# Late V spread over six passes, the first pair's V kept on chip, and side matmuls moved ahead of the products

### What is the reference?

```python
qkv = (x @ w_qkv).reshape(B, L, 3, H, D).transpose(2, 0, 3, 1, 4)   # x is normalised
q, k, v = (qkv[0], qkv[1], qkv[2])
q = _apply_rope(q, cos, sin)
k = _apply_rope(k, cos, sin)
attn = jnp.einsum('bhqd,bhkd->bhqk', q, k) * scale
attn = jax.nn.softmax(attn, axis=-1)
out = jnp.einsum('bhqk,bhkd->bhqd', attn, v)
```

### What does the change do?

Three things change. Late V takes six passes: passes 0 to 3 compute one tile a group for pairs 4 and 5, in eight products of 256 columns where there were eight of 512; passes 4 and 5 compute two tiles a group for pairs 6 and 7, in sixteen of 256 columns. Its stores and the loads of V are put where this needs them, and the weights of the output projection, which take the place of late V's weights, are loaded at pass 6. In the prologue the V of pair 0 is copied from PSUM to its place in `Vb[0]` and never goes through memory; ScalarE copies each tile in two instructions, and the store holds three pairs. In every step the side matmuls stand between the scores and the products with V. Two hunks that only count one more constant (7 to 8) are left out.

```diff
@@ -28,7 +28,12 @@
 NE = E * R // 128
 NTE = 12
 
-VPASS = 4
+VPASS = 6
+
+
+def late_v(h):
+
+    return (4, 1) if h < 4 else (6, 2)

 def third(h, s):
@@ -50,7 +55,7 @@

     b, steps = {}, [[] for _ in range(NIT)]
-    cost = {"C1": 0.28, "C2": 0.2, "T": 0.3, "X": 0.3}
+    cost = {"V": 0.5, "C1": 0.28, "C2": 0.2, "T": 0.3, "X": 0.3}
 
     def put(*name):
         b[name] = len(b)
@@ -93,7 +98,7 @@
             if g:
                 todo.append((("NK", h + 1, g - 1), 1))
             if h < VPASS:
-                todo.append((("V", h, g), 8))
+                todo.append((("V", h, g), 8 * late_v(h)[1]))
             todo.append(third(h, g))
             spread(h, SLOT * g + 1, todo, SLOT - 1, SLOT - 1)
         at(241, h, ("NK", h + 1, NG - 1), 0, 1)
@@ -306,6 +311,10 @@
             mid1 = T2("mid1", [128, NE * 512], BF16)
         xT, mid, xlb = [xT0, xT1], [mid0, mid1], [xl0, xl1]
 
+        def first_tile(h, s):
+
+            return 4 * s + (h if h < 4 else 2 * (h - 4))
+
         def slot(tt):
 
             return tt % 8 if tt < NTE else tt - 4
@@ -350,9 +359,9 @@
 
         def head_cols(t, g, tl):
 
-            o = (g % 2) * 2080
-            return t[:, o:o + 2080].rearrange(
-                "p (h t a x) -> p h t a x", h=4, t=4, a=2)[:, :, tl, :, 0:64]
+            o = (g % 2) * 1560
+            return t[:, o:o + 1560].rearrange(
+                "p (h t a x) -> p h t a x", h=3, t=4, a=2)[:, :, tl, :, 0:64]

@@ -409,31 +418,33 @@
             def v_store(g):
                 e.wait_ge(vev, 4 * (g + 1))
                 e.dma_start(
-                    out=vscr[0:4, :, g * 520:(g + 1) * 520].rearrange(
+                    out=vscr[1:4, :, g * 520:(g + 1) * 520].rearrange(
                         "h p x -> p h x"),
-                    in_=vst[:, (g % 2) * 2080:(g % 2) * 2080 + 2080].rearrange(
-                        "p (h x) -> p h x", h=4)).then_inc(d_vo[g % 2], 16)
+                    in_=vst[:, (g % 2) * 1560:(g % 2) * 1560 + 1560].rearrange(
+                        "p (h x) -> p h x", h=3)).then_inc(d_vo[g % 2], 16)
+
+            stored = [0, 0]
 
             def v_store_late(m):
 
                 h, s = divmod(m, NG)
-                kt = 4 * s + h
+                hp, nt = late_v(h)
+                kt, w = first_tile(h, s), nt * VW
                 e.wait_ge(pr_free, BLK["V", h, s] + 1)
                 e.dma_start(
-                    out=vscr[4:8, :, kt * VW:(kt + 1) * VW].rearrange(
+                    out=vscr[hp:hp + 2, :, kt * VW:kt * VW + w].rearrange(
                         "h p x -> p h x"),
-                    in_=vst2[m % 2].rearrange("p (h x) -> p h x", h=4)
-                    ).then_inc(d_v2[m % 2], 16)
+                    in_=vst2[m % 2][:, 0:2 * w].rearrange(
+                        "p (h x) -> p h x", h=2)).then_inc(d_v2[m % 2], 16)
+                stored[m % 2] += 1
 
             def vb_load(hp, j):
 
                 for i in range(2):
                     if hp < 4:
-                        e.wait_ge(d_vo[i], 16 * (2 * j + 2))
-                    elif hp == 4:
-                        e.wait_ge(d_v2[i], 16 * (24 + 2 * j + 2))
+                        e.wait_ge(d_vo[i], 16 * 8)
                     else:
-                        e.wait_ge(d_v2[i], 16 * 32)
+                        e.wait_ge(d_v2[i], 16 * stored[i])
                 e.dma_start(out=Vb[hp % 2][:, j * 2080:(j + 1) * 2080],
                             in_=vscr[hp, :, j * 2080:(j + 1) * 2080]
                             ).then_inc(d_vb[j], 16)
@@ -460,15 +471,12 @@
                     d_sp[g % 3], 16)
                 if g:
                     v_store(g - 1)
-                if g >= 5 and g % 4 == 1:
-                    vb_load(0, g // 4 - 1)

             for i in range(2):
                 e.wait_ge(d_sp[1 + i], 16 * 5)
                 xg_load(NG + i)
             v_store(NG - 1)
-            vb_load(0, 3)
             e.wait_ge(d_sp[0], 16 * 6)
             for n in range(NG, HP * NG):
                 hp, s = divmod(n, NG)
@@ -478,20 +486,20 @@
                 m = n - NG - 3
                 if 0 <= m < VPASS * NG:
                     v_store_late(m)
-                if s == 6:
-                    if hp == 1:
-                        e.wait_ge(d_vo[0], 16 * 8)
-                        e.wait_ge(d_vo[1], 16 * 8)
-                    else:
+                if s == 6 and hp not in (4, 6):
+                    if hp > 1:
                         e.wait_ge(o_done, STEPS * (hp - 1) + KT)
                         e.wait_ge(pr_done, BLK["C2", hp - 2, 3] + 1)
-                    if hp != VPASS:
-                        for j in range(4):
-                            vb_load(hp, j)
-
-                m -= 1
-                if m // NG == VPASS - 1 and m % 4 == 3:
-                    vb_load(VPASS, m % NG // 4)
+                    for j in range(4):
+                        vb_load(hp, j)
+
+
+                h, j = divmod(m - 1, NG)
+                if h in (3, 5) and j % 4 == 3:
+                    if j == 3:
+                        e.wait_ge(o_done, STEPS * h)
+                        e.wait_ge(pr_done, BLK["C2", h - 1, 3] + 1)
+                    vb_load(h + 1, j // 4)
             for tt in range(NT):
                 if tt < 4:
                     e.wait_ge(pr_free, BLK["E", 2 * tt + 1] + 1)
@@ -509,7 +517,7 @@
             e.memset(cst[:, 1:2], 0.0).then_inc(consts, 1)
             e.memset(ones_bf[:], 1.0).then_inc(consts, 1)
             e.memset(ones2[:], 1.0).then_inc(consts, 1)
-            for t in (vst[:, 0:4160], vst2[0][:], vst2[1][:]):
+            for t in (vst[:, 0:3120], Vb[0][:], vst2[0][:], vst2[1][:]):
                 e.memset(t.rearrange("p (k x) -> p k x", x=65)[:, :, 64:65],
                          1.0).then_inc(consts, 1)
             e.wait_ge(d_x[3], 16)
@@ -730,8 +738,8 @@
 
                 h, r = divmod(J, STEPS)
                 qc, kt = divmod(r, KT)
-                if qc == 0 and kt % 16 == 0:
-                    e.wait_ge(d_vb[kt // 16], 16 * (h + 1))
+                if h and qc == 0 and kt % 16 == 0:
+                    e.wait_ge(d_vb[kt // 16], 16 * h)
                 if J >= NIT - 2:
                     e.wait_ge(exp_done, J + 1)
                 if kt == 0:
@@ -870,11 +878,15 @@
                 elif kind == "V":
                     if h == 0 and name[2] == 0 and lo == 0:
                         e.wait_ge(d_wv1, 16)
+                    kt, col = first_tile(h, name[2]), (late_v(h)[0] - 4) * 128
                     for m in range(lo, hi):
-                        o = m * 512 + h * 128
-                        i = e.matmul(p[:], xg_of(h + 1, name[2])[:, o:o + 128],
-                                     wv1[:, m * 512:(m + 1) * 512],
-                                     start=(m == 0), stop=(m == CH - 1))
+                        t, c = divmod(m, CH)
+                        o = c * 512 + (kt + t) % 4 * 128
+                        i = e.matmul(p[:, t * 256:t * 256 + 256],
+                                     xg_of(h + 1, name[2])[:, o:o + 128],
+                                     wv1[:, c * 512 + col:c * 512 + col + 256],
+                                     start=(c == 0), stop=(c == CH - 1),
+                                     skip_group_check=True)
                 elif kind == "C1":
                     if lo == 0:
                         e.wait_ge(q0_done, h + 1)
@@ -904,14 +916,14 @@
             for J in range(NIT):
                 if J + 2 < NIT:
                     scores(J + 2)
+                for name, lo, hi in SIDE[J]:
+                    side(name, lo, hi)

                 if J % KT == 1:
                     outputs(J - 1)
                 if J % KT:
                     outputs(J)
-                for name, lo, hi in SIDE[J]:
-                    side(name, lo, hi)

             def turn_late(kind, tt):
@@ -1212,11 +1224,16 @@
                 m = NG * h + s
                 p = written("V", h, s)
                 wait_pos(e, d_v2[m % 2], 16 * (m // 2))
-                e.tensor_copy(
-                    vst2[m % 2].rearrange("p (h a x) -> p h a x", h=4, a=2)[
-                        :, :, :, 0:64],
-                    p.rearrange("p (h a x) -> p h a x", h=4, a=2)
-                    ).then_inc(pr_free, 1)
+                nt = late_v(h)[1]
+
+                for t in range(nt):
+                    i = e.tensor_copy(
+                        vst2[m % 2][:, 0:2 * nt * VW].rearrange(
+                            "p (h t a x) -> p h t a x", h=2, t=nt, a=2)[
+                            :, :, t, :, 0:64],
+                        p[:, t * 256:t * 256 + 256].rearrange(
+                            "p (h a x) -> p h a x", h=2, a=2))
+                i.then_inc(pr_free, 1)

             def residual_stats(tt):
@@ -1452,9 +1469,13 @@
                 if tl == 0 and g >= 2:
                     e.wait_ge(d_vo[g % 2], 16 * (g // 2))
                 e.wait_ge(v_mm, v + 1)
+
```

(9 more changed lines are left out.)

### Where does the old version spend its time?

The page is one execution under the profiler, slowest core; times in us unless marked ns, Lnnn a source line. Parts: engine busy times, 40 slices in busy tenths (PEclk is TensorE's granted clock), DMA queues, the critical chain, the costliest instruction groups (busy, mean ns, idle before and its releaser), DMA issues.

```text
span 2521.1 us, 66612 instructions; the slowest of 8 cores (2503.9 to 2521.1 us)
## 1 busy us (share of the span) xinstructions
PE 2276.6 (90%) x25425; PEld 1111.3 (44%) x25425; DVE 761.1 (30%) x1624; ACT 2236.9 (89%) x2284; POOL 488.9 (19%) x394
## 2 busy tenths in 40 slices
PE   4777899999999999999999989999899989899998
PEld 2333344444444444444444444444444444444444
DVE  5776332212222232223222221222112211113335
ACT  2444599999999999999999999999999999999982
POOL 2211131112211121112111311122112211102131
PEclk9999999999999999999999999999999999899999
DMA  7899835433644254424443442224232431301112
GB/s 228 251 263 272 219 109 158 107 99 91 144 110 110 68 167 110 110 64 136 120 119 98 122 160 102 102 76 144 102 104 74 150 111 61 77 10 35 34 61 101
DMA packets 118890, 301.20 MB, mean 119 GB/s; under 512 B 42923, under 2 KB 51245, under 8 KB 101558
## 3 DMA queue, kind: packets, MB, share of 16 engines
q1 hardware_dynamic: 114262, 277.54, 38.0%
q0 software_dynamic: 4320, 19.40, 3.6%
HBM read 265.18 MB, written 42.21 MB: 122 GB/s over the span
## 4 chain that ended last, share of the span: by engine, by line
PE 43%; ACT 36%; issue 10%; DVE 6%; DMA 3%; ACTq 1%; SPq 0%; POOL 0%; DVEq 0%; POOLq 0%
ACT PT L1512 36%; PE O L741 13%; PE S L721 13%; PE PR L608 6%; DMA x<-xb 2%; PE PR L875 2%; DVE bnb L1020 2%; PE VP L653 1%; DVE PT L1037 1%; PE PR L791 1%; PE PR L760 1%; DVE t L1055 1%; ACTq L372 1%; PE PR L617 1%; PE PTX L644 1%
## 5 line engine op out<-in xcount | busy, mean ns | idle before, releaser
L1512 ACT ACTIVATE PT<-S,Mb 128x1024 bf16<-128x1024 f32 x2048 | 2097.9, 1160 | 47.0 <-PE S L724 40.1
L721 PE MATMUL S<-Qb,Kb 64*128 64x512 bf16 x2048 | 790.0, 386 | 114.5 <-ACT PT L1512 89.5
L741 PE MATMUL O<-Vb,PT 128*128 128x65 bf16 x16384 | 864.3, 196 | 5.4 <-DVE oqm L1160 2.7
L741 PEld LDWEIGHTS O<-Vb,PT 128*128 128x128 bf16 x16384 | 619.5, 98 | 474.4 <-issue 474.4
L724 PE MATMUL S<-Qb,Kb 64*128 64x512 bf16 x2048 | 804.4, 393 | 0.0
L524 POOL TENSOR_TENSOR t<-sh,sin 128x512 f32<-128x512 f32 x160 | 204.1, 1275 | 1579.9 <-DVE sh L1052 1557.3
L721 PEld LDWEIGHTS S<-Qb,Kb 64*128 64x128 bf16 x2048 | 189.7, 93 | 641.0 <-issue 620.8
L608 PE MATMUL PR<-xg,wkq 128*128 128x512 bf16 x1280 | 424.8, 385 | 3.6 <-DVE t L1055 2.2
L1052 DVE LOAD_MASK_SELECT sh<-PR x160 | 2.2, 14 | 875.3 <-PE PR L608 875.3
L724 PEld LDWEIGHTS S<-Qb,Kb 64*128 64x128 bf16 x2048 | 189.6, 93 | 0.1
L875 PE MATMUL PR<-wp_s,xg 128*128 128x512 bf16 x512 | 168.8, 380 | 11.9 <-DVE t L1055 11.9
(11 more groups left out here) (153 smaller groups left out, 1124.4 us busy)
## 6 DMA issues: line engine op xcount, KB each, us to landing
xg<-xscr SPq DMA_DIRECT2D x112, 1024.0 KB, 7.7
x<-xb SPq DMA_DIRECT2D x64, 512.0 KB, 11.7
cos<-cosK SPq DMA_DIRECT2D x128, 256.0 KB, 3.8
sin<-sinK SPq DMA_DIRECT2D x128, 256.0 KB, 4.9
Vb<-vscr SPq DMA_DIRECT2D x32, 520.0 KB, 10.0
xscr<-xg SPq DMA_DIRECT2D x16, 1024.0 KB, 11.9
vscr<-Vb SPq DMA_DIRECT2D x16, 520.0 KB, 12.6
vscr<-vst SPq DMA_DIRECT2D x64, 130.0 KB, 6.4
```

Source lines behind the costliest of these rows:

```text
L721: e.matmul(s[:, 0:512], k[0:64, kt * 128:(kt + 1) * 128], q[0:64, qc * 512:(qc + 1) * 512], start=True, stop=True, tile_position=(0, 0))
L741: i = e.matmul(OA[ab][:, j * 65:(j + 1) * 65], PT[J % 4][:, ab * 512 + j * 128: ab * 512 + (j + 1) * 128], Vb[h % 2][:, kt * VW + ab * 65: ...
L1512: e.activation(out=PT[J % 4][:], in_=S[J % 2][:], func=AF.Exp, bias=Mb[h % 2][:, qc:qc + 1], scale=LAM).then_inc(exp_done, 1)
```

### What were the times without the change?

| | before |
|---|---|
| median of 3 runs | 2514.79 us (2511.78 to 2522.61) |
| profiled execution: time / span of its slowest core | 2522.6 / 2521.1 us |
| spans of its cores | 2503.9 to 2521.1 us |
| busy: TensorE / ScalarE / VectorE / GpSimd | 90% / 89% / 30% / 19% |
| chain that ended last: TensorE / ScalarE | 43% / 36% |
| exponentials (PT), 2048 | 2097.9 us busy, 47.0 us idle before them |
| V stores of the prologue / loads of V | 16 / 32, 520 KB each |
| stores of late V | 64 of 130 KB |

### What was predicted before the run?

ScalarE's exponentials were taken to pace the passes, with TensorE just past them where late V is computed, and DMA to be 96% busy in the prologue. 2515 - 6 - 7 - 5 = 2497 us, range 2478 to 2515.

### Did it help?

The kernel now needs 0.68% less time.

The changed kernel takes 2501.93 us (median of 6 runs) against 2519.87 us for the kernel before in the same number of runs; the ratio is 0.9932, with a 95% interval of 0.9909 to 0.9954. The mean span of the eight cores is 2492.3 us after. In the first thirteen the kernel before took 2513.7 us as a mean, so that against them the change is 14 us of the slowest core, and 3 of the 17 us lie between two sets of runs of one kernel. The last 2 us of the 14 are cores that lie closer together.

The account below looks back on a forecast made before the run.

Parts of the forecast that it names:

- the cost of late V is that of a threshold: Passes 0 to 3: late V costs 34 us; half the load costs less than half, so two thirds, 23 us, recovered.
- the term for the passes: Attention passes: 23 us recovered in passes 0 to 3, 17 us paid in passes 4 and 5, net 6 us gained.
- half of 14 us of DMA time saved: Prologue: some 3.7 MB less DMA traffic, 14 us at 259 GB/s with engines 96% busy; half counted, 7 us.
- the term of 5 us: End of the prologue chain: the wait for the last V store (9.29 us) goes, of which 5 us counted.
- The forecast counted nothing: Every step: side matmuls ahead of the products change neither its work nor its first instruction, the scores; no gain counted.
- The way to the slower side that had been named: Passes 0 to 3 recover only 17 us, narrow V products add 15 us in passes 4 and 5, prologue nothing: 2530 us; slower 0.10.

Follow-up runs that it names:

- the first thirteen: Thirteen later runs of the unchanged kernel before, taken with the follow-up experiments: mean span 2504.6 us over the eight cores, 2513.7 us as a mean time.

### Why was the prediction right in total, with two of its terms missized?

**The main cause.** The kernel is faster because late V is spread: alone, in the kernel before, the spread gave 0.9956 (0.9941 to 0.9970), 9.6 us of mean span of the eight cores, out of 12.3 us for the whole change. With the spread alone undone, the other two parts in place, the kernel took 1.0023 of the time before.

**Why the spread pays.** The forecast said that the cost of late V is that of a threshold, so that half the V work in a step costs less than half. That held. Before, a pass with late V took about 269.8 us and one without 261.3, 8.5 us more. At half rate (half the V work in each step) a pass takes 263.4 us, 2.1 more: three quarters came back, where two thirds had been assumed. Passes 4 and 5, which now have late V at the old, full rate, pay 7 us each, where 8.5 had been assumed. So the term for the passes was 6 us in the forecast, and 9.6 us of mean span when the spread was run alone. Two thresholds are behind it, and a stretch of pass 4 of the kernel after, at full rate, shows both (start us, us, engine, instruction):

```profile
1486.62 0.39 PE L729 MATMUL S<-Qb,Kb 64*128 64x512 bf16 x1
...
1486.94 0.60 PE L616 MATMUL PR<-xg,wkq 128*128 128x512 bf16 x2
...
1487.39 0.41 PE L749 MATMUL O<-Vb,PT 128*128 128x65 bf16 x8
...
1487.73 0.39 PE L729 MATMUL S<-Qb,Kb 64*128 64x512 bf16 x1
...
1488.05 0.39 PE L616 MATMUL PR<-xg,wkq 128*128 128x512 bf16 x1
...
1488.62 0.39 PE L729 MATMUL S<-Qb,Kb 64*128 64x512 bf16 x1
...
1489.27 0.67 DVE L1067 TENSOR_TENSOR t<-PR,cos 128x512 f32<-128x512 f32 x1
...
1490.09 0.27 PE L885 MATMUL PR<-wp_s,xg 128*128 128x256 bf16 x1 [0.78 <-DVE t L1067]
...
1491.08 1.11 ACT L1533 ACTIVATE PT<-S,Mb 128x1024 bf16<-128x1024 f32 x1 [0.68 <-PE S L732]
```

One threshold is throughput: a step with two side products of 512 columns takes TensorE 1.11 us from scores to scores, one with a single product 0.89 us, and ScalarE wants new scores every 1.00 us. A group is 15 steps with the side work for 512 tokens; groups with Q products have many steps of the first kind: 16.0 us at full rate, 15.2 at half. The other is a PSUM bank: the two banks are used in turn, so that K and V, with the norm between them, share one; where V stands in the step just behind K, VectorE has not yet read K out, V waits 0.7 to 0.8 us and the next exponential is late. One such step costs 0.8 us in each group with the scores of token 0 (15.9 us against 15.05). At half rate the static list puts V two steps behind K there, and the group takes 15.0.

But the bank waits moved rather than went. By the static list, V stands one step behind K in the groups with the scores of token 0 at full rate and in those with its outputs at half rate, and two steps behind in all others but the first; nearly all of V's waits (sixteen of eighteen on the cores profiled, before and after) are where it is one. So at half rate the four groups with the outputs of token 0 took 15.9 us on average, more than at full rate (15.5 to 15.6): the gain of the half-rate passes is a sum of the other groups' gains and this loss. Moving V ahead of the norm, into the other bank, shows it: these groups took 15.2 us, and the half-rate passes fell by a further 1.5 to 3.7 us each. The full-rate passes rose by 1.7 to 3.4, since the next block then waited for V's copies.

**The prologue was oversized.** The forecast counted 12 us there: half of 14 us of DMA time saved, and 5 us for the store and the cosine load at the end of the chain. Putting the first V back through memory cost 4.9 us of mean span in the changed kernel; the direct copy added to spread and old order was worth 1.8 us (2494.3 to 2492.5), and added to the old spread and the new order nothing that shows (2509.7 us, 1.0023 of the time before, with it and without it). So 0 to 5 us, not 12. The first failed step is the one from the DMA engines' busy share to time. Busy engines were taken for the limit of the prologue; the share did fall, from 0.96 to 0.84, but the first exponential came between 281.7 and 286.5 us in all profiled kernels, with no order by whether the first V went through memory (281.7, 282.7, 285.0 and 286.5 us with it, 282.4 to 284.4 without). The profiled execution of the kernel before was one with a late prologue (286.5 us, the latest of all). The second is that the chain of one core, the slowest, with its store of 9.29 us and the cosine load behind it, was taken for all. The wait itself is real; here it is on core 6 of the kernel before (start us, us, engine, instruction):

```profile
303.10 0.69 DVE L1055 TENSOR_TENSOR t<-PR,cos 128x512 f32<-128x512 f32 x1 [6.93 <-DMA cos<-cosK]
...
303.93 0.59 PE L608 MATMUL PR<-xg,wkq 128*128 128x512 bf16 x2 [3.62 <-DVE t L1055]
```

It cost three of that kernel's eight cores 3.8 to 5.5 us in steps 10 to 16 of pass 0, and the other five 0.7 or less. Over the four profiled kernels with this V in memory it cost 1 to 2.5 us of mean span, up to 7 us on one core, and in the four with the direct copy 0.3 us or less. So the term of 5 us is 1 to 2.5; where the rest of the difference between the runs arises stays open.

**The order.** The forecast counted nothing, since neither the work of a step nor its first instruction changes. Within the changed kernel that held: with the old order it took 0.9941 of the time before, against 0.9932. It is not a rule: alone, in the kernel before, the new order cost 0.23% (0.10 to 0.36), 5.8 us of mean span, and with the spread but without the direct copy it cost 2.9 us (2494.3 to 2497.2; 0.9956 to 0.9979 of the time before). A side block that waits for its bank then also holds up the products behind it, and at the end of a query block two steps of products come together there: the wait grew from 0.79 to 1.64 us at all 24 such places of the eight cores in passes 4 to 6, and TensorE's granted clock fell behind 20 of them, against 3 before. The step missed was that order matters where an instruction waits. In the changed kernel late V leaves one pass without it, not three, and of these three passes the wait occurs in pass 6 alone, which takes 264.3 us against 262.0 with the old order. That the whole does not show these 2.3 us is not explained: in the two profiled executions passes 1 and 4 are 2.3 and 1.8 us shorter with the new order.

**The sum.** 6 + 7 + 5 us was forecast, 18; measured 12.3 us of mean span and about 17 of the slowest core (14 against the later runs of the kernel before). That the total came so close is in part luck: the passes gave more and the prologue less, two errors that offset each other. The way to the slower side that had been named (excess in proportion, narrow V products costing more) did not occur: at 256 columns full-rate groups take the 16.0 us they took at 512.

### What carries over to other kernels?

When a steady loop is paced by one engine, extra work on another costs by threshold: spread it until no step exceeds the pace, and look at the step times one by one, since an average hides whether a step is too full or one instruction waits. After such a change look where the waits have gone: the sum of a wait can stay the same while it moves to other steps. In an in-order queue put work that is ready ahead of work that may wait. A high DMA share in one profiled stretch is not yet time to be won; look at several executions, and at all cores, for the event that ends the stretch.

### What did the runs show of the hardware?

An exponential that finds its scores ready starts 1.00 us after the one before; one that comes late takes 1.11 us by itself, so a late score costs 0.1 us beyond its wait. The Trainium skill, page "ScalarE: Activation LUTs", section "What ACT_TABLE_LOAD costs", gives 280 ns plus 0.833 ns for each element and an overlap of 93 ns back to back, by which 1024 elements would take an estimated 1.13 us alone and 1.04 us in a row; the trace agrees within 4%.

In the kernel before with the new order alone, TensorE waited 1.64 us for a bank in one step of pass 6 (at 2028.6 to 2030.3 us of core 6). Near the end of that wait its granted clock fell to the lower level (1.2 GHz), where it stayed for most of the next stretch, and a score matmul took 0.60 us instead of 0.37. Windows of that core: PE, PEld, DVE, ACT and POOL busy us, then the granted clock, DMA share and GB/s:

```profile
2022.00:2027.00 5.00, 4.81 (x64) 2.67 (x60) 0.00 (x0) 5.00 (x7) 0.00 (x0) 1.00 0.09 33
2027.00:2032.00 5.00, 3.01 (x37) 1.63 (x34) 2.93 (x8) 3.11 (x4) 2.18 (x2) 0.79 0.00 0
2032.00:2037.00 5.00, 5.00 (x66) 2.89 (x67) 0.00 (x0) 4.46 (x4) 0.35 (x1) 0.53 0.65 200
```

In the kernel before, at the same place, the wait was 0.79 us and the granted clock of the windows from 2027 and from 2032 us 1.00. Of the 24 waits of 1.64 us at such places, 20 were followed by the lower level and four were not; of the 24 of 0.79 us, three were. The Trainium skill, page "TensorE: Matmul & The Clock Gate", section "HAM oscillation — how this bites in real kernels", tells of waits for DMA between bursts of matmuls that bring the clock back to half; the trace agrees in kind (0.53), with a wait for a bank in place of one for DMA.
